# A 47-block expert stage and its weight loads: block tokens kept in a ring of their own, and the high halves of the first four weight chunks made by ScalarE instead of loaded

## The edit

It has two parts, and each has small things beside it.

At the start, the high halves of chunks 0 to 3 are no longer loaded: ScalarE copies them from `staging` (`first_hi`), between the copies that it makes anyway, and counts them in `early_hi`. GpSimd's queue loads from chunk 4 on, the first when two low halves are made. VectorE makes the low halves of chunks 0, 1 and 2; GpSimd begins with chunk 3. On VectorE chunk 0 goes ahead of both `x_low`, chunk 1 ahead of the adapter mask and chunk 2 behind `xa_low`. ScalarE begins with a one-column Silu. The second unread product is 256 columns wide instead of 512.

In the expert stage, VectorE copies the token column of each block's `xs` tile into a ring of its own, `tok` with 16 columns; the indirect DMA takes its row numbers there, and the rows of block b are loaded when y of block b-8 has been made. `LATE` becomes 33, so that blocks 33 to 44 use accumulators 0 and 1 in turn; the four reads of accumulator 2 wait for the additions of blocks 32, 34, 36 and 38.

```diff
-HI_RING = 5
+HI_RING = 4
+EARLY = 3
...
-LATE = NBLK - XSR
+LATE = NBLK - XSR - 2 * NACC
+TOKR = 16
...
+        tok = sb("tok", [P, TOKR], I32)
...
+        def hi_wait(eng, n):
+
+            if n <= EARLY:
+                eng.wait_ge(early_hi, n + 1)
+            else:
+                eng.wait_ge(hi_in[n % HI_RING], 16 * (n // HI_RING))
...
             def rows_in(b):
 
                 if b >= XSR:
-                    old = b - XSR
-                    sp.wait_ge(y_out[ACC[old]], 16 * NTH[old])
+                    sp.wait_ge(y_done, b - XSR + 1)
...
             for h in range(NT // 2):
-                b = LATE + h - 1
+                b = LATE - 1 + 2 * h
                 sp.wait_ge(y_out[ACC[b]], 16 * NTH[b])
...
-            for n in range(4):
-                load_hi(n)
-                if n == 0:
-                    pool.memset(ident[:, :], 0.0).then_inc(ident_zero, 1)
...
+            pool.memset(ident[:, :], 0.0).then_inc(ident_zero, 1)
...
-            for n in range(2, FIRST_WO):
+            pool.wait_ge(lo_done, EARLY - 1)
+            load_hi(EARLY + 1)
+            for n in range(EARLY, FIRST_WO):
                 split(n)
...
-                                        out_offset=bass.IndirectOffsetOnAxis(xs[:, b % XSR, TOKEN:TOKEN + 1].bitcast(I32), 0),
+                                        out_offset=bass.IndirectOffsetOnAxis(tok[:, b % TOKR:b % TOKR + 1], 0),
...
+            def first_hi(n):
+
+                _src, hi, _lo = chunks[n]
+                act_e.wait_ge(raw_in[n % 2], 16 * (n // 2 + 1))
+                copy(hi, staging[:, n % 2, 0:hi.shape[-1]]).then_inc(early_hi, 1)
+
+            act_e.wait_ge(powers_set, 2)
+            act_e.activation(silu_g[:, 0, 0:1], cst[:, C_EPS:C_EPS + 1], ACT.Silu)
+            first_hi(0)
             for k in range(KD):
                 x_hi(0, k)
+            first_hi(1)
             for i in range(2):
                 xa_hi(0, i)
+            first_hi(2)
+            first_hi(3)
...
             dve.memset(act[:, 0, :], 0.0).then_inc(act_zero, 1)
+            first_split(0)
             x_low(0, 0)
-            first_split(0)
             x_low(0, 1)
+            first_split(1)
...
-            dve.wait_ge(eidx_done, 1)
-            dve.tensor_copy(eidx_f[:, :], eidx[:, :]).then_inc(eidx_f_done, 1)
-            first_split(1)
...
                 xa_low(0, i)
+            first_split(2)
+            dve.wait_ge(eidx_done, 1)
+            dve.tensor_copy(eidx_f[:, :], eidx[:, :]).then_inc(eidx_f_done, 1)
...
             def rows_lo(b):
                 dve.wait_ge(xsT_hi_done, b + 1)
                 dve.tensor_tensor(**lo_part(xsT_lo[:, b % 2, :], xs_bank[b % 2], xsT_hi[:, b % 2, :])).then_inc(xsT_lo_done, 1)
+                if b < SENT:
+                    dve.tensor_copy(tok[:, b % TOKR:b % TOKR + 1], xs[:, b % XSR, TOKEN:TOKEN + 1].bitcast(I32))
...
-            def first_clock(n):
+            def first_clock(n, cols=GROUP):
...
-            first_clock(1)
+            first_clock(1, D)
```

More of the change, by code:

```diff
@@ L262, in build @@
         hi_in = [sem(f"hi_in{i}") for i in range(HI_RING)]
+        early_hi = sem("early_hi")
         lo_done = sem("lo_done")
@@ L532, in load_hi @@
                 pool.dma_start(chunks[n][1], chunks[n][0]).then_inc(hi_in[n % HI_RING], 16)
-            for n in range(4):
-                load_hi(n)
-                if n == 0:
-                    pool.memset(ident[:, :], 0.0).then_inc(ident_zero, 1)
[L538 to L545, removed]
+            pool.memset(ident[:, :], 0.0).then_inc(ident_zero, 1)
+            pool.iota(eidx[:, :], pattern=[[1, NE]], base=0, channel_multiplier=0).then_inc(eidx_done, 1)
+            pool.iota(part_id[:, :], pattern=[[0, 1]], base=0, channel_multiplier=1).then_inc(mask_step, 1)
+            pool.memset(cst[:, C_EXP:C_EXP + 1], -0.5).then_inc(powers_set, 1)
+            pool.memset(fill[:, :], 0.0).then_inc(fill_ready, 1)
+            pool.memset(cst[:, C_EPS:C_EPS + 1], EPS).then_inc(powers_set, 1)
+            pool.wait_ge(ident_zero, 1)
+            pool.affine_select(out=ident[:, :], in_=ident[:, :], compare_op=ALU.not_equal, fill=1.0,
+                               base=0, pattern=[[-1, P]], channel_multiplier=1).then_inc(ident_done, 1)
             def split(n):
@@ L550, in split @@
                 pool.wait_ge(raw_in[n % 2], 16 * (n // 2 + 1))
[L551 removed]
+                hi_wait(pool, n)
                 pool.wait_ge(lo_done, n)
                 pool.tensor_tensor(**lo_part(lo, staging[:, n % 2, 0:hi.shape[-1]], hi)).then_inc(lo_done, 1)
[L555 removed]
+            pool.wait_ge(lo_done, EARLY - 1)
+            load_hi(EARLY + 1)
+            for n in range(EARLY, FIRST_WO):
                 split(n)
[L557 removed]
+                if n == EARLY:
                     pool.wait_ge(fill_ready, 1)
@@ L978, in first_split @@
                 _src, hi, lo = chunks[n]
-                dve.wait_ge(raw_in[n], 16)
-                dve.wait_ge(hi_in[n], 16)
-                dve.tensor_tensor(**lo_part(lo, staging[:, n, 0:hi.shape[-1]], hi)).then_inc(lo_done, 1)
+                dve.wait_ge(raw_in[n % 2], 16 * (n // 2 + 1))
+                hi_wait(dve, n)
+                dve.tensor_tensor(**lo_part(lo, staging[:, n % 2, 0:hi.shape[-1]], hi)).then_inc(lo_done, 1)
             def x_low(g, k):
@@ L1651, in attention_out @@
                     mm.then_inc(y_full, 1)
-            def first_clock(n):
+            def first_clock(n, cols=GROUP):
                 for _ in range(n):
-                    pe.matmul(wide[:, 0, :], act[:, 0, 0:P], act[:, 0, :], start=True, stop=True, skip_group_check=True)
+                    pe.matmul(wide[:, 0, 0:cols], act[:, 0, 0:P], act[:, 0, 0:cols], start=True, stop=True, skip_group_check=True)
             def unread_products(n, bank):
```

## The program it belongs to

```python
gate = lora_linear(x, Wg, Ag, Bg, idx)        # 256 -> 1024
up   = lora_linear(x, Wu, Au, Bu, idx)
c    = lora_linear(silu(gate) * up, Wd, Ad, Bd, idx)
h = rms(c, ln_w); q, k = rope(h @ wq, h @ wk); v = h @ wv
a = c + softmax(causal(q k^T / 8)) v @ wo     # 32 heads, 8 key heads
h = rms(a, ff_ln_w)
topv, topi = top_k(h @ wg, 4); weights = scatter(softmax(topv), topi)
y = (silu(h @ w1[e]) * (h @ w3[e])) @ w2[e]   # for each expert e
out = x + a + sum_e weights[:, e] * y[e]
```

## Where the time went without the edit

| What | us |
|---|---|
| median of three runs | 519.99 |
| the profiled execution, own time | 519.2 |
| its span | 517.4 |
| TensorE busy | 486.7 |
| VectorE busy | 356.2 |
| GpSimd busy | 270.7 |
| ScalarE busy | 215.9 |

### Profiler output for the unedited kernel

The page is one execution under the profiler, slowest core; times in us unless marked ns, Lnnn a source line. Parts: engine busy times, 40 slices in busy tenths (PEclk is TensorE's granted clock), DMA queues, the critical chain, the costliest instruction groups (busy, mean ns, idle before and its releaser), DMA issues.

```text
span 517.4 us, 9264 instructions
## 1 busy us (share of the span) xinstructions
PE 486.7 (94%) x2965; PEld 411.8 (80%) x2965; DVE 356.2 (69%) x694; ACT 215.9 (42%) x476; POOL 270.7 (52%) x279
## 2 busy tenths in 40 slices
PE   7899999998989999999999999888799998999877
PEld 3788888887776898989798989776378887878765
DVE  3534241235888989999989898986488666666575
ACT  1322223224333333343343433434177566777660
POOL 2686611104686626252565556655235576777660
PEclk9999999999999999999999999999999999999998
DMA  8988789999642020101030312977786556666578
GB/s 281 306 271 275 249 255 340 339 340 341 190 142 64 1 52 2 42 0 42 3 86 0 92 37 64 341 260 262 254 259 101 99 98 102 97 103 99 94 145 254
DMA packets 67137, 82.53 MB, mean 159 GB/s; under 512 B 20993, under 2 KB 57090, under 8 KB 67074
## 3 DMA queue, kind: packets, MB, share of 16 engines
q1 hardware_dynamic: 56338, 61.16, 39.4%
q0 software_dynamic: 10752, 20.78, 17.9%
HBM read 45.54 MB, written 33.24 MB: 152 GB/s over the span
## 4 chain that ended last, share of the span: by engine, by line
PE 54%; DVE 15%; DMA 14%; issue 7%; POOL 4%; ACT 3%; SPq 1%; POOLq 0%; ACTq 0%; DVEq 0%
PE ringA L1464 19%; PE wide L1464 14%; PE ringT L1464 11%; DMA moe_acc<-y,xs 6%; DMA xs<-moe_rows 4%; DVE z L1137 4%; PE ringT L1572 3%; PE wide L1882 3%; DVE oT_lo L1117 2%; POOL moe_acc L728 2%; DMA staging<-in_cond_w 1%; DVE qs L1055 1%; DVE qc L1055 1%; DMA head_hi<-in_cond_head 1%; PE wide L1849 1%
## 5 line engine op out<-in xcount | busy, mean ns | idle before, releaser
L728 POOL DMA_INDIRECT moe_acc<-y,xs x45 | 82.5, 1832 | 55.4 <-ACT y L739 42.1
L592 POOL TENSOR_TENSOR qr<-qc,qs 128x256 f32<-128x256 f32 x80 | 56.9, 736 | 34.7 <-DVE qs L1055 33.5
L1464 PE MATMUL ringT<-ew,xsT_hi 128*128 (+1 forms) x188 | 60.3, 402 | 0.5 <-DVE xsT_lo L1336 0.5
L1464 PE MATMUL ringA<-qkvw_hi,hT_hi 128*128 128x512 f32 x96 | 40.7, 424 | 4.2 <-DVE qs L1055 3.5
L635 POOL DMA_INDIRECT moe_rows<-hx,slot x32 | 32.8, 1026 | 15.1 <-issue 8.1
L1464 PE MATMUL ringA<-qkvw_hi,hT_lo 128*128 128x512 f32 x96 | 37.7, 392 | 0.0
L1464 PE MATMUL ringA<-qkvw_lo,hT_hi 128*128 128x512 f32 x96 | 37.6, 391 | 0.0
L1464 PE MATMUL ringT<-ew,xsT_lo 128*128 (+1 forms) x94 | 37.0, 394 | 0.0
L1464 PEld LDWEIGHTS ringT<-ew,xsT_hi 128*128 128x128 f32 x188 | 32.0, 189 | 4.9 <-DVE xsT_lo L1336 0.8
L1351 DVE TENSOR_TENSOR w_lo<-ew,w_hi 128x512 fp32r<-128x512 f32 x31 | 21.5, 692 | 20.0 <-ACT w_hi L738 20.0
L1464 PE MATMUL ringA<-wo_hi,oT_hi 128*128 128x256 f32 x112 | 34.8, 310 | 0.0
(11 more groups left out here) (303 smaller groups left out, 1515.5 us busy)
## 6 DMA issues: line engine op xcount, KB each, us to landing
moe_rows<-fill SPq DMA_DIRECT2D x8, 2208.0 KB, 19.7
ew_raw<-in_expert_w SPq DMA_DIRECT2D x16, 512.0 KB, 5.9
xs<-moe_rows SPq DMA_DIRECT2D x47, 138.0 KB, 2.6
staging<-in_cond_w SPq DMA_DIRECT2D x8, 576.0 KB, 4.1
cw_hi<-in_cond_w POOLq DMA_DIRECT2D x8, 576.0 KB, 5.5
v_blk<-v SPq DMA_DIRECT2D x32, 128.0 KB, 3.4
ew<-in_expert_w SPq DMA_DIRECT2D x16, 256.0 KB, 6.4
qkvw_hi<-in_qkv_w POOLq DMA_DIRECT2D x6, 512.0 KB, 5.6
```

Source lines behind the costliest of these rows:

```text
L592: last = pool.tensor_tensor(rot[:, :, f, :], cos[:, :, f, :], sin[:, :, 1 - f, :], ALU.add)
L728: pool.indirect_dma_start(out=acc_dram[ACC[b]], out_offset=bass.IndirectOffsetOnAxis(xs[:, b % XSR, TOKEN:TOKEN + 1].bitcast(I32), 0), in_ ...
L1464: mm = pe.matmul(out, a, b, start=first and i == 0, stop=last and i == 2, skip_group_check=True)
```

## Forecast, written ahead of the run

The prediction took the start as bound by weights loaded twice and the expert stage by too short a ring of row tiles. Gains of 3.4 and 4.5 us make 7.9, so 519.99 becomes 512.1; range 508.2 to 517.0.

## Measured

The changed kernel took 515.28 us (median of 4 runs, 514.95 to 516.51), the kernel before 520.34 beside it (519.49 to 523.37). So the gain lies somewhere between 5 and 8 us. Forecast were 7.9 us and 512.1. The direction and the mechanism were right; the places where the time came from were not quite those of the sum. The profiled execution of the changed kernel took 514.95 us with a span of 513.2 (before: 519.2 and 517.4).

What follows compares the result with a forecast made beforehand.

Steps and rivals of the forecast that it cites:

- the sum: Whole kernel: 3.4 us won at the start plus 4.5 in the expert stage, 7.9 us together, giving 512.1.
- alone with x it should land some 0.8 us sooner, at about 4.6: Start: the head's staging load, without GpSimd's loads beside it, lands at about 4.6 us.
- Rival 2: Start: gives nothing, or about 1 us if head and adapter indices land no earlier; 514.5; chance 0.12.
- I add 0.3: Start: one or two more adapter products may run at the slow clock, 0.2 us each; 0.3 us allowed.
- ScalarE's copy (6.8 to 8.0): Start: chunk 1's high half copied from 6.8 to 8.0 us, its low half then done at 9.4.
- is the same and keeps the gain: Middle, from the start to the expert stage: TensorE's chain is unchanged and the start's 3.4 us stay won.
- 26 of them 66.0: Expert stage: 26 undisturbed steps of 2.54 us take 66.0 us, against 73.2 before.
- the 7.2 us: Expert stage: TensorE's stalls over 26 steps in the old code, 7.2 us, all expected to go.
- A round on one accumulator: Expert stage, blocks 34 to 44: landing 4.4 us plus 1.0 to the next start, five rounds, no slack.
- the burst: Expert stage: reads of accumulator 2 come together when block 38's y is ready, costing the additions' chain 1.3 us once.
- Rival 1: Expert stage: the accumulator wait replaces the removed one from block 34; only the start is won, 516.6; chance 0.16.
- Rival 3 and 4: Expert stage: third, y ring still holds rows, 514.6, chance 0.06; fourth, accumulators make it slower, 524.1, chance 0.03.
- the signs: Signs in new profile: first adapter product near 7.2, gate_up(0) near 11.0, gate_up(1) near 15.2, additions 2.6 to 2.8 us apart.

Runs made afterwards that it cites:

- the first pair: First profiles of the kernel before and the changed kernel, one execution each: spans 517.4 and 513.2 us.
- filled start: Changed kernel with one more unread 128x256 product before TensorE waits for the identity, and the second one at 512 columns; ratio 0.988 to the kernel before.
- the changed kernel's copy: Changed kernel run again without edit for a second profile; 0.9873 of the kernel before, median 517.11 against 522.92 us.
- the copies: Changed kernel and kernel before, each run again without edit for a second profile; 0.9873 and 0.9975 of the kernel before.
- three copies: Changed kernel with the token column copied three times in each expert-stage block, once for use; 0.9872 of the kernel before.

## Looking back

### Why the prediction was right, and where it was not

**Start: 3.4 us forecast, 2.2 in the first pair.** The part alone gave 3.1 by its ratio; the seven profiles with the changed start have `gate_up(1)` at 16.4 us on average against 18.79 and 19.23, so some 2.6. Three steps of the working failed.

First, "alone with x it should land some 0.8 us sooner, at about 4.6" and "I let it come at 4.1". The head's `staging` came at 5.35 (before: 5.39) and x at 4.37 (4.36), though 2.1 MB less were asked for in the first 5 us. GpSimd's loads did not hold up the first two of SyncE's. They held up those behind: the adapter indices landed 5.8 us after their issue instead of 8.8, and chunk 1's `staging` at 7.91 instead of 8.52. The adapter products began at 8.03 and not at 7.2. Rival 2 had the head and the indices land no earlier than now; the half on the head came true.

Second, "I add 0.3" for slow products. With the 3.53 us read from the rows that allows 3.83 for the twelve adapter products. They took 4.41 us (8.03 to 12.44) in the first profile, 0.6 more; at the upper level alone they take 2.83 (filled start, 7.96 to 10.79), and in four of the seven profiles they took 2.8 to 3.0.

Third, the way to `gate_up(1)`. "ScalarE's copy (6.8 to 8.0)" of chunk 1 begins when ScalarE is free; the landing of chunk 1's `staging` was put at nothing. It came at 7.44 to 8.37, so copy and low half ended 1.2 us late in the first profile. VectorE's list has the mask behind that low half, and the mask products began at 11.38 instead of 10.2. From the mask on the steps had about the lengths of the sum. The chain of waits of the changed kernel's copy shows it:

```profile
1.85 6.47 DMA staging<-in_cond_w
...
8.34 1.18 ACT cw_hi L747
...
9.61 0.06 DVE cw_lo L1002
...
12.51 1.23 ACT xa_hi L747 x2
13.74 1.06 ACT cw_hi L747
...
14.90 1.37 DVE cw_lo L1002
...
16.31 0.73 PE ringT L1488 x2
```

From the landing of chunk 1's `staging` to `gate_up(1)` it is 8.0 us in seven of the ten profiles with a changed start, among them 7.44 to 15.43 (start alone), 8.09 to 16.07 (filled start) and 8.32 to 16.31 (copy). In the other three it is 8.7 to 9.4, and these are the ones in which `gate_up(0)` started at 12.44 or later. So TensorE's clock doesn't matter there unless it is later than this chain, as in the first profile. The new bound of the start is that landing and the order of VectorE's list. Taking the mask ahead of chunk 1's low half was not tried.

One more thing lies in the old start, and the sum had no term for it. A low half of 512 columns takes VectorE 0.69 us, but 2.64 us when GpSimd has just begun one of its own, and then it ends 0.6 us behind GpSimd's. In the first profile of before:

```profile
19.36 2.69 POOL L553 TENSOR_TENSOR cw_lo<-staging,cw_hi 128x1152 fp32r<-128x1152 f32 x1
19.97 2.64 DVE L1033 TENSOR_TENSOR actp_lo<-act,actp_hi 128x512 fp32r<-128x512 f32 x1 [0.70 <-ACT actp_hi L738]
```

There VectorE's two `xa_lo` ended at 16.08, just when GpSimd began chunk 2. In the two profiles of the old start whose adapter products began at 10.26 and 10.47, both `xa_lo` ran into GpSimd's (6.4 and 6.2 us for the two instead of 1.3), and `gate_up(1)` started at 23.93 and 23.80. The changed kernel cannot meet this: GpSimd begins with chunk 3, which waits for chunk 2's low half, and that stands behind `xa_lo` on VectorE. How often the timed runs of the kernel before met it is not known.

**Middle: "is the same and keeps the gain" holds.** The first pair says otherwise (3.35 us lost), but the copies take 356.56 and 356.68 us. The wait near 343 us, which one profile of fourteen lacks, and the stretches at half clock come with the execution.

**Expert stage: 4.5 us forecast, 6.0 in the first pair, 4.5 by the ratio of the part alone.** Over the profiles with the stage's old code (133.19, 131.99, 130.75) and its new code untouched (127.23, 127.31, 127.71, 126.93) the means are 4.7 us apart. "26 of them 66.0" was exact: 66.05 or 66.06 in all ten profiles with the new code, so the stalls went as said. But the 7.2 us were the upper end of what the old code shows: a copy took 70.4 us for the same steps and the start alone 69.4, stalls of 4.3 and 3.3. That the size by the ratio is the forecast's is in part luck: the stalls were put too high, and so was the lateness of the last addition. It started 2.4 us behind its y, but in the old code it was late as well, by 1.2 us in the first profile and 2.1 and 2.3 in the other two, and the forecast counted 2.6 as new. Within the additions two terms were off. A round on one accumulator was put at 4.4 + 1.0 = 5.4 us; by itself it keeps to y's 5.08 (471.49, 476.63, 481.65 for blocks 34, 36, 38), and when late it takes 4.74 and 4.62 (488.73, 493.47, 498.09). So there was slack, 0.4 us a round, where the forecast saw none. Against it the burst was put at 1.3 us and costs about 2: the round over it took 7.08 us (481.65 to 488.73). From block 34 to the last addition I had 28.0 us; it took 26.6.

**The token copy.** The row first: additions beside it last 2008 ns in the median, before 2013, with three copies 2011. The rule of the Trainium skill (SBUF — State Buffer, "SBUF: two separate sides"), by which a VectorE copy inside SBUF can hold up GpSimd's descriptors, is stated there for a copy that runs in a 2-port mode, with the fp32 copy as its example. The copy here is of one int32 column, and no run tells in which mode it ran. In the issuing instructions nothing of a hold-up shows at this size, and no row excludes it for larger copies.

**Tail: 14.5 us forecast, 15.1 in the first pair, 14.1 in the copy.** The last landing took 5.10 us instead of 3.81, 1.3 us more; what came behind the last landing was 0.7 us shorter. In the copy the last landing took 4.75 us.

**Rivals.** Rival 1 names the right place: from block 40 on the accumulators make the additions late, by 2 to 3 us, not by 7. Rival 2 was right for the landing of the head and wrong for that of the adapter indices, which came 3.0 us sooner. Rival 3 and 4 did not occur: no load into a freed tile of the ring is waited for, and the longest round was 7.08 us, once. Of the signs, two failed (7.2 for the first adapter product, 11.0 for `gate_up(0)` in the first profile) and one was only met in part (15.2; 15.4 to 17.3 came). A fourth failed too, and it was one of those that were to show the prediction wrong: additions from block 34 on over 3 us apart. They are 2.66 us apart on average (26.6 us for ten), but 3.13 once and 4.52 once, at the burst.

### What to carry to other kernels

When a ring is freed by a consumer's progress instead of by a transfer's landing, the stalls can go at once, and they can be counted beforehand by the undisturbed step, in more than one profile, since they were 3.3 to 7.2 us here in the same code; what is then late is the last transfer that still goes through the old gate, so look at what else is in flight there. Bulk reads beside a chain of small additions that has little slack make it late wherever they are put: in a burst, spread, or later, the additions beside 1 MB of reads started 1 to 3 us behind their y, or the reads themselves ended later. A difference in code that neither kernel changed should be looked for in a second profile of the same kernel before it is explained.

### What was not expected of the hardware

Two loads at the head of SyncE's queue landed at the same time (4.37 and 5.35 us) with and without 2.1 MB in GpSimd's queue beside them, while those behind them in the queue gained: the adapter indices, 16 KB, landed 5.8 us after their issue instead of 8.8. An operation of VectorE took nearly four times as long, 2.64 us instead of 0.69, beside one of GpSimd's. TensorE's clock rose at different times in the same code: the adapter products began at either level. And the granted clock fell to half for about 7 us in the middle of nine of the fourteen profiles, which is worth 2 to 3 us each time, more than most of the edits tried here.
